# Conditioned attention on one core: batch two is normalised on ScalarE, the first maxima are split ahead of other GpSimd work, and the steps past the last maximum are laid out anew

## What was changed

- Batch two is normalised by ScalarE (a scale by `rstd` and a bias `drop`, which GpSimd computes) instead of by GpSimd; its statistics are taken five blocks earlier.
- GpSimd splits the first pair's maxima ahead of the styling of the weights `ww` and `wu` and of the rest of the demodulation, which go behind it; the squares of the styled weights on ScalarE go to steps 10 to 16. The styled weights lie in the values' buffer of batch two instead of in `AT`.
- From step 118 (`LAG`) on, scores use six PSUM banks (4, 5, 6, 0, 1, 2) instead of three, a step's four score products stand together, the values of the step before are weighed in one go, and the last turn follows the scores of step 118.
- Of the first terms of batch two's eight output tiles two stay in the last steps (120 and 122); six come after the last exponential, ahead of the second terms.
- The last pair's output and sums are moved by two queues, SP's and ScalarE's, with a wait for each half of the columns, and VectorE divides in halves.
- Some events of GpSimd and of the DMA queue stand at other steps, and some waits have semaphores of their own.

```diff
-        wsty = AT[:].rearrange("p g t -> p (g t)")[:, 0:4 * HH * H].rearrange("p (i a h) -> p i a h", i=4, a=HH)
+        wsty = vv[:, TB:TB + 4].rearrange("p i n d -> p i (n d)").rearrange("p i (a h) -> p i a h", a=HH)
...
+        LAG = ALL - (BLOCKS + LEAD) // 2 + 1
         banked = opening + beside_first
         OPEN = len(banked)
         banked.append(("turn", 0))
         for v in range(ALL):
             p, s = divmod(v, STEPS)
-            if s == TURN_AT and p + 1 < PAIRS:
+            if s == TURN_AT and p + 1 < PAIRS and v < LAG:
                 banked.append(("turn", p + 1))
             banked += [("st", v, c, hd) for c in range(C) for hd in range(2)]
             if v in beside:
                 banked.append(beside[v])
+            if s == TURN_AT and p + 1 < PAIRS and v >= LAG:
+                banked.append(("turn", p + 1))
         index = {unit: n for n, unit in enumerate(banked)}
-        bank_of = [ST_BANK + n % 4 if n < OPEN else ST_BANK + (n - OPEN) % ST_BANKS for n in range(len(banked))]
+        FREED = index[("st", LAG, 0, 0)]
+        FREE_BANKS = (4, 5, 6, 0, 1, 2)
+        bank_of = [ST_BANK + n % 4 if n < OPEN else ST_BANK + (n - OPEN) % ST_BANKS if n < FREED else
+                   FREE_BANKS[(n - FREED) % len(FREE_BANKS)] for n in range(len(banked))]
...
+        def last_output(eng, hd):
+
+            eng.wait_ge(pv_free, PAIRS)
+            rows_of = (HG - 2 + hd) * D
+            for c in range(C):
+                row = 32 * (2 * hd + c)
+                eng.dma_start(AT[rows_of:rows_of + D, G - 1, c * 512:(c + 1) * 512],
+                              ob[row:row + D, (PAIRS - 1) % 2]).then_inc(at_last[c], 16)
+            eng.wait_ge(rlast_ready, 1)
+            for c in range(C):
+                row = 32 * (2 * hd + c) + D
+                eng.dma_start(RD[rows_of:rows_of + D, (G - 1) % 2, c * 512:(c + 1) * 512],
+                              rlast[row:row + D]).then_inc(rd_last[c], 16)
...
-                if p == 0:
-                    sp.wait_ge(squared, 2 * B * HH)
...
-            events += [(qk_step(g, m) + 2.0, "pieces", (g, m)) for g in range(1, G) for m in (Q, K)]
+            events += [(qk_step(g, m) + 3.0, "pieces", (g, m)) for g in range(1, G) for m in (Q, K)]
...
-            move_output(PAIRS - 1)
-            sp.wait_ge(rlast_ready, 1)
-            for hd in range(2):
-                for c in range(C):
-                    row = 32 * (2 * hd + c) + D
-                    sp.dma_start(RD[(HG - 2 + hd) * D:(HG - 1 + hd) * D, (G - 1) % 2, c * 512:(c + 1) * 512],
-                                 rlast[row:row + D]).then_inc(rd_last, 16)
+            last_output(sp, 0)
...
+            def demodulate_rest():
+                pool.wait_ge(squared, 2 * B * HH)
+                nc.gpsimd.memset(vv[:, TB:NT, :, D:VW], 1.0).then_inc(v_ones_ready, 1)
+                taken(pool, "sums", V)
+                sums = dsum[:, V:U + 1].rearrange("p w b a -> p (w b a)")
+                nc.gpsimd.tensor_scalar(sums, sums, 1e-8, None, ALU.add).then_inc(dcoef_own, 1)
+                pool.wait_ge(dcoef_own, 1)
+                for b in range(B):
+                    demodulate(V, 3, b)
+                pool.wait_ge(dcoef_ready, 2 * B)
+                pool.wait_ge(s2_loaded, 32)
+                nc.gpsimd.tensor_tensor(vs2[:].rearrange("p b a -> p (b a)"), dcoef[:, V].rearrange("p b a -> p (b a)"),
+                                        s2col[:].rearrange("p b a -> p (b a)"), ALU.mult).then_inc(vs2_ready, 1)
+
+            def shift(k):
+
+                t = slice(k * TB // 2, (k + 1) * TB // 2)
+                pool.wait_ge(rstd_ready, k + 1)
+                nc.gpsimd.tensor_tensor(drop[:, t], mv[:, t, 0], rstd[:, t], ALU.mult).then_inc(drop_own, 1)
+                pool.wait_ge(drop_own, k - B + 1)
+                nc.gpsimd.tensor_tensor(drop[:, t], zeros[:, 0:TB // 2], drop[:, t], ALU.subtract).then_inc(drop_ready, 1)
+
             pool.wait_ge(lo_ready, 4)
-            for b in range(B):
-                pool.wait_ge(s2_spread[b], 16)
-            for n in range(4):
-                style(n, W + n // B, n % B)
             style_tokens(2)
             style_tokens(3)
-            inverse_roots(2)
-            pool.wait_ge(rstd_ready, 3)
-            for t in range(TB, TB + TB // 2):
-                nc.gpsimd.tensor_scalar(X[:, t], X[:, t], mv[:, t, 0:1], rstd[:, t:t + 1],
-                                        ALU.subtract, ALU.mult).then_inc(xhat_ready, 1)
-            inverse_roots(3)
-            pool.wait_ge(rstd_ready, 4)
-            for t in range(TB + TB // 2, NT):
-                nc.gpsimd.tensor_scalar(X[:, t], X[:, t], mv[:, t, 0:1], rstd[:, t:t + 1],
-                                        ALU.subtract, ALU.mult).then_inc(xhat_ready, 1)
-            nc.gpsimd.memset(vv[:, TB:NT, :, D:VW], 1.0).then_inc(v_ones_ready, 1)
...
+            for k in (2, 3):
+                inverse_roots(k)
+                shift(k)
...
-            events = [(qk_step(g, m) + 1.2, "low", (g, m)) for g in range(1, G) for m in (Q, K)]
+            events = [(qk_step(g, m) + 1.8, "low", (g, m)) for g in range(1, G) for m in (Q, K)]
             events += [(block_step(BLOCKS * p + BLOCKS - 1) + 1.0, "max", p) for p in range(PAIRS)]
-            events += [(spread_step(g) + 2.0, "normalise", g) for g in range(G - 1)]
+            events += [(block_step(BLOCKS - 1) + 1.1, "style", n) for n in range(4)]
+            events += [(SQUARES_STEP + 8.0, "demodulate", None)]
+            events += [(spread_step(g) + 4.2, "normalise", g) for g in range(G - 1)]
             events += [(v + 0.9, "add", unit) for v, unit in beside.items() if unit[0] in ("skip", "att")]
             for _, what, v in sorted(events, key=lambda e: e[0]):
                 if what == "low":
                     split_low(*v)
                 if what == "max":
                     split_max(v)
+                if what == "style":
+                    style(v, W + v // B, v % B)
+                if what == "demodulate":
+                    demodulate_rest()
...
-            events += [(block_step(11) + 0.1, "stats", 2), (block_step(13) + 0.1, "stats", 3)]
+            events += [(block_step(6) + 0.1, "stats", 2), (block_step(8) + 0.1, "stats", 3)]
...
-            dve.wait_ge(rd_loaded, 16 * G)
-            dve.wait_ge(rd_last, 64)
-            for i in range(2):
-                dve.wait_ge(ob_moved[i], 80 * PAIRS // 2)
-            nc.vector.tensor_tensor(AT[:, G - 1], AT[:, G - 1], RD[:, (G - 1) % 2], ALU.mult).then_inc(at_ready, 1)
...
-            SQUARES_AT = index[("qk", 1, Q, 1)]
+            def norm_apply(k):
+                act.wait_ge(drop_ready, k - B + 1)
+                for t in range(k * TB // 2, (k + 1) * TB // 2):
+                    nc.scalar.activation(X[:, t], X[:, t], ACT.Identity, scale=rstd[:, t:t + 1],
+                                         bias=drop[:, t:t + 1]).then_inc(xhat_ready, 1)
+
             for n, unit in enumerate(banked):
                 if n == 2:
                     square_styles()
...
                 if unit == ("v", 0):
                     first_stack(1, K, 1, 3)
                     first_stack(1, Q, 1, 4)
-                if SQUARES_AT <= n < SQUARES_AT + 4:
-                    i = n - SQUARES_AT
+                if unit == ("qk", 1, Q, 3):
+                    norm_apply(2)
+                if unit == ("qk", 1, K, 1):
+                    norm_apply(3)
+                if unit[0] == "st" and unit[2:] == (0, 0) and unit[1] in range(SQUARES_STEP, SQUARES_STEP + 8, 2):
+                    i = (unit[1] - SQUARES_STEP) // 2
                     squares(i, W + i // B, i % B)
-                if unit[0] == "st" and unit[2:] == (0, 0) and beside.get(unit[1], unit)[0] == "wu":
-                    scale_weights(*beside[unit[1]][1:])
+                if unit[0] == "st" and unit[2:] == (0, 0) and beside.get(unit[1] + 1, unit)[0] == "wu":
+                    scale_weights(*beside[unit[1] + 1][1:])
...
+            last_output(act, 1)
...
+                elif n >= FREED:
+                    pe.wait_ge(block_taken, N_BLOCKS)
...
+            def first_terms(i):
+                last_tile(i, skip_terms(TB + i) + [att_term(TB + i, 0)], True, False)
...
-            tiles = 0
             for v in range(ALL):
                 p, s = divmod(v, STEPS)
                 n = index[("st", v, 0, 0)]
-                if s == TURN_AT and p + 1 < PAIRS:
+                k = BLOCKS + LEAD + 2 * v
+                turn = s == TURN_AT and p + 1 < PAIRS
+                if turn and v < LAG:
                     fill(n - 1)
-                k = BLOCKS + LEAD + 2 * v
                 fill(n)
                 fill(n + 1)
-                if v in beside:
+                if v >= LAG:
+                    fill(n + 2)
+                    fill(n + 3)
+                    if turn:
+                        fill(n + 4)
+                    weigh_values(v - 1, 0)
```

(42 more changed lines are left out.)

## The program it belongs to

```python
s1, s2 = cond[:, :H], cond[:, H:]
t = x * s1[:, None, :]
mu = mean(t, -1); var = mean((t - mu) ** 2, -1)
t = (t - mu) * rsqrt(var + 1e-5)
dcoef = lambda w, s: rsqrt(einsum('oi,bi->bo', w ** 2, s ** 2) + 1e-8)
q = heads((t @ wq.T) * dcoef(wq, s1)); k = heads((t @ wk.T) * dcoef(wk, s1))
v_flat = (t @ wv.T) * dcoef(wv, s1) * s2
attn = softmax(q @ k.T / sqrt(16))
out = merge(attn @ heads(v_flat)) @ ww.T * dcoef(ww, s2)
skip = v_flat @ wu.T * dcoef(wu, s2)
return x + out + skip
```

## Baseline

| | before |
|---|---|
| time, median of 2 executions | 500.0 us (495.65 and 504.35) |
| profiled execution: its time | 498.17 us |
| profiled execution: its span | 496.3 us |
| TensorE busy (share of the span) | 442.7 us (89%) |
| VectorE busy | 346.9 us (70%) |
| ScalarE busy | 331.5 us (67%) |
| GpSimd busy | 88.9 us (18%) |
| exponentials on ScalarE (L697), mean of one | 597 ns, 512 of them |
| score block products on TensorE (L836), mean of one | 485 ns, 512 of them |
| maxima on VectorE (L549), mean of one | 1222 ns, 256 of them |
| chain that ended last: TensorE, VectorE, GpSimd | 76%, 8%, 6% of the span |

### One profiled run, no edit

One profiled execution on the slowest core, in us unless ns is written; L12 is line 12 of the kernel. 1 busy time (PEld: TensorE's weight loads), 2 busy tenths in 40 slices (PEclk: granted clock), 3 DMA queues, 4 the chain that ended last, 5 costly groups with the idle time before them and its releaser, 6 DMA issues.

```text
span 496.3 us, 8995 instructions
## 1 busy us (share of the span) xinstructions
PE 442.7 (89%) x3570; PEld 217.1 (44%) x3570; DVE 346.9 (70%) x344; ACT 331.5 (67%) x656; POOL 88.9 (18%) x145
## 2 busy tenths in 40 slices
PE   4879917999999999999988899999999999999954
PEld 3645503444444444444444344444444443445523
DVE  6467915778787878787878588878787889940023
ACT  2312503788888777888889778787787788866630
POOL 6207692000202000001012002111111130000000
PEclk9898975899999999999999899999999999989987
DMA  7328906030336420304243204030313120000102
GB/s 215 103 44 279 187 0 256 1 70 9 70 137 208 167 75 9 78 2 118 89 129 118 67 18 109 13 69 9 70 31 94 44 65 6 14 3 15 35 14 93
DMA packets 22263, 38.84 MB, mean 78 GB/s; under 512 B 5550, under 2 KB 14254, under 8 KB 22222
## 3 DMA queue, kind: packets, MB, share of 16 engines
q1 hardware_dynamic: 20478, 37.09, 26.7%
q10 hardware_dynamic: 1744, 1.18, 0.9%
HBM read 19.92 MB, written 14.93 MB: 70 GB/s over the span
## 4 chain that ended last, share of the span: by engine, by line
PE 76%; DVE 8%; POOL 6%; issue 4%; ACT 3%; DMA 3%; SPq 1%; POOLq 0%; DVEq 0%
PE ps L860 25%; PE ps L836 16%; PE ps L818 15%; PE ps L748 12%; DVE mx L549 5%; PE ps L869 4%; ACT ob L640 2%; PE ps L743 2%; DMA Wr<-in_L_cond_q_weight_dram 2%; ACT prob L697 1%; POOL X L407 1%; POOL X L412 1%; PE ps L729 1%; DVE hi L585 1%; PE ps L811 1%
## 5 line engine op out<-in xcount | busy, mean ns | idle before, releaser
L549 DVE TENSOR_REDUCE mx<-ps 128x2 f32<-128x1024 f32 x256 | 311.0, 1222 | 87.6 <-PE ps L836 86.1
L697 ACT ACTIVATE prob<-ps 128x512 f32<-128x512 f32 x512 | 277.1, 597 | 73.2 <-PE ps L818 67.2
L860 PE MATMUL ps<-prob,vv 128*32 128x256 f32 x2048 | 155.7, 395 | 8.4 <-ACT ob L640 7.9
L836 PE MATMUL ps<-kst,qst 48*128 48x512 f32 x512 | 125.6, 485 | 4.6 <-DVE mx L549 3.6
L818 PE MATMUL ps<-qst,kst 51*128 51x512 f32 x512 | 117.2, 439 | 1.4 <-DMA qst<-mT 1.4
L836 PEld LDWEIGHTS ps<-kst,qst 48*128 48x128 f32 x512 | 49.3, 188 | 82.1 <-issue 72.4
L860 PEld LDWEIGHTS ps<-prob,vv 128*32 128x32 f32 x2048 | 47.3, 109 | 81.2 <-issue 29.0
L818 PEld LDWEIGHTS ps<-qst,kst 51*128 51x128 f32 x512 | 61.3, 188 | 34.0 <-ACT prob L697 21.3
L439 POOL TENSOR_TENSOR mpc<-nm,zeros 128x16 bf16<-128x16 f32 x16 | 3.5, 221 | 193.8 <-DVE nm L554 193.8
L748 PE MATMUL ps<-xT,WT 128*128 128x256 f32 (+1 forms) x112 | 34.5, 433 | 0.5 <-DVE xT L527 0.4
L748 PEld LDWEIGHTS ps<-xT,WT 128*128 128x128 f32 x112 | 19.1, 189 | 12.7 <-issue 10.8
(11 more groups left out here) (72 smaller groups left out, 233.6 us busy)
## 6 DMA issues: line engine op xcount, KB each, us to landing
qst<-q_pieces SPq DMA_DIRECT2D x30, 192.0 KB, 3.5
kst<-k_pieces SPq DMA_DIRECT2D x30, 192.0 KB, 4.4
q_pieces<-hi SPq DMA_DIRECT2D x4, 1024.0 KB, 4.2
k_pieces<-hi SPq DMA_DIRECT2D x4, 1024.0 KB, 5.4
X<-in_x_dram SPq DMA_DIRECT2D x4, 512.0 KB, 8.1
q_pieces<-lo SPq DMA_DIRECT2D x4, 512.0 KB, 5.0
k_pieces<-lo SPq DMA_DIRECT2D x4, 512.0 KB, 6.3
AT<-ob SPq DMA_DIRECT2D x64, 32.0 KB
```

The lines of the kernel that those rows point to most:

```text
L549: nc.vector.tensor_reduce(mx[:, p % 2, 2 * r:2 * r + 2], ps[:, bank:bank + 2], AX.X, ALU.max).then_inc(block_taken, 1)
L697: last = nc.scalar.activation(prob[:, v % 4, c, hd], ps[:, bank], ACT.Exp, scale=SCALE)
L836: last = nc.tensor.matmul(ps[:, 2 * (k % 2) + hd], qst[rows(hd, HEAD_ROWS), p % SLOTS, qt * P:(qt + 1) * P].bitcast(F32R), kst[rows(hd, HE ...
L860: last = nc.tensor.matmul(ps[row:row + VW, PV_BANK, col], vv[:, b * TB + s, 2 * (p % (HH * PG)) + hd], prob[:, v % 4, c, hd, col], start=( ...
```

## A guess before measuring

TensorE was taken to bound the kernel through most of its span, untouched by the change. The terms 12 + 2 - 1 + 10 + 1 = 24 us off 498.2 gave about 474 us, 8 times in 10 between 465 and 483.

## Measured

Change in run time: -5.0%.

The changed kernel takes 473.5 us (median of 11 executions, 468.97 to 476.31) against 500.1 us (median of 10): 0.9501 of the time before, 95% interval 0.9449 to 0.9553. The profiled execution has a span of 471.4 us, 24.9 less than before. TensorE's busy time hardly differs (440.4 us against 442.7); its share of the span rises because the span is shorter.

What follows compares the result with a forecast made beforehand.

Steps and rivals of the forecast that it cites:

- First weights about 12 us earlier: Opening: with GpSimd free at 60 us, the turn follows TensorE's last projection at once; first weights start about 12 us earlier.
- A shorter wait gives back 2 us more: Opening, 80 to 100 us: clock of 0.71 after the long wait; a shorter wait should return another 2 us or so.
- The shift of the first weights counts in full: Opening: the whole earlier start of the first weights, 12 us, entered the sum as time saved.
- The squares on ScalarE in the main stretch cost 1 us: Steps 10 to 16: squares come back on ScalarE, some 4 us on an engine with slack, charged at 1 us.
- Past the last maximum 10 us: Last steps: six tiles moved out, ScalarE's exponentials bound a step at 2.4 us instead of 3.67; about 10 us less.
- The last gap gives 1 us: End: six tiles fill 8.9 us of TensorE's idle gap; closing products (5.33 us) run at full clock, about 1 us less.

Runs made afterwards that it cites:

- The opening's part alone: Kernel before with batch two normalised on ScalarE, first maxima split at once, styles, squares and demodulation later; tail unchanged: 486.2 us, ratio 0.9763.
- the tail's part alone: Kernel before with six banks from step 118, later last turn, six first terms in the last gap, last moves on two queues: 485.6 us, ratio 0.9700.

## Looking back

### Why the prediction was right, and where its terms were off

The forecast was 474 us, between 465 and 483, the measured median 473.5, 0.9501 of before (0.9449 to 0.9553). The main cause of the gain is that two waits are gone which lay outside the long stretch where TensorE is the limit. One was for GpSimd's late split of the first maxima: the first weights (the first scores of the steps, of which the exponential makes the attention weights) start at 67.8 us instead of 80.0. The other was ScalarE's, between its exponentials in the last ten steps: with six of the output tiles' first terms moved out and six PSUM banks in place of three it is nearly gone, and from the last maxima to the last output copy it takes 28.1 us instead of 39.1. The opening's part alone, put into the kernel before, took 486.2 us, the tail's part alone 485.6, and each shortened its own stretch as in the whole change (11.4 and 14.1 us; the whole change 10.7 and 14.0).

1. *First weights about 12 us earlier, because GpSimd splits the first maxima as soon as they are there.* Right: 12.2 us, and counted from the first maxima 8.2 us instead of 20.2. What makes it is the order of GpSimd's work together with the earlier statistics, not ScalarE's help. With the normalisation given back to GpSimd and the rest of the change kept, its eight passes ended at 57.7 us, before the maxima were there (58.0), and the kernel took 470.4 us, 0.9445 of before (interval 0.9322 to 0.9567), no more than the changed one. With the late statistics of before as well, so that only the order was changed, the first weights came 12.3 us behind the maxima. ScalarE's help with late statistics was not tried.

2. *A shorter wait gives back 2 us more, because less runs at half clock.* Wrong in sign; this is the step that failed. The prediction took the half-speed stretch for a consequence of the wait's length. In the profile the clock fell to half (the lower level of 1.2 and 2.4 GHz) between 66 and 68 us in both kernels: before, after some 4 us without any product; after, at 67.4 us, when TensorE had been busy for 1.3 of the last 3.5 us, in the second of two waits of 1.1 and 1.5 us. It rose again at about 91.4 us before, 11.4 us behind the first weights, and at 84.4 after, 16.6 us behind them. So more useful work ran at half speed than before, and the stretch from the first weights to the first output copy grew from 29.2 to 31.3 us. Extra products in the two waits ahead of the first weights kept the granted clock at 1.00, and this stretch fell to 25.3 us, the whole kernel to 467.6 us (0.9359 of before, 0.9260 to 0.9459; all four executions are faster than the fastest of the change). With 25.3 us as the price of this work at full speed, the fall of the clock cost the changed kernel 6.0 us and, by the same price as an estimate, the old one 3.9: of the 12.2 us that the earlier start brought, 2.1 went back in these two profiled executions. The size varies. Three other traces with the new start took 30.5 to 30.6 us for the stretch, and with the tail's part alone, whose start is the old one, it took 26.7, since there the clock rose 5.1 us behind the first weights. In no trace with this early start did the shorter wait give anything back. Nor is the half-speed stretch as long in every execution: the changed kernel's fastest (468.97 us) has a mean granted clock of 0.988 over its 466.9 us, 5.6 us of clock lost in all, less than the 8.5 us that 17.0 us at half speed make in the profiled one. The Trainium skill's page "TensorE: Matmul & The Clock Gate" (Part 1, What's actually happening) says that the throttled clock is the default and that activity releases it; the run with the extra products agrees in that activity kept it at full speed. No row here tells why the clock rose after 11.4 us of weights and scores in one kernel and after 16.6 in the other.

3. *The shift of the first weights counts in full.* Not on top of the clock. With the statistics late and GpSimd normalising, the first weights started 12.3 us behind the first maxima instead of 8.2, and still the first output was copied 39.5 us behind them in both; the clock rose 6.7 us behind the first weights in one and 16.6 in the other. That kernel took 0.9472 of before (0.9427 to 0.9518), not distinguishable from the change. The last 4 us of the earlier start were worth nothing against the profiled execution of the change, and 0.7 to 0.9 us against three other traces with the early start (38.7 to 38.8 us).

4. *The squares on ScalarE in the main stretch cost 1 us.* Nothing was lost: from the first output copy to the last maxima it took 329.4 us, 0.7 less than before. TensorE kept the pace there: from 110 to 428 us it was busy for 310.4 of the 318 us, before for 307.8.

5. *Past the last maximum 10 us, by a step of 2.4 us in place of 3.67.* Right in sum (10.9), off in its parts. The 2.4 was four times the mean record of an exponential (0.597 us); in one piece twenty of them took 9.90 us, so a step is 1.98 us. The Trainium skill's page "ScalarE: Activation LUTs" (What ACT_TABLE_LOAD costs) says that activations which follow one another directly overlap by about 93 ns; the trace of before agrees, where four in one piece take 2.08 us with records of about 0.594, so that one follows the other every 0.495. In the piece of twenty the records are longer (median 0.706 us) and overlap more. Against that, the two steps which still carry first terms are longer. The prediction did not price the banks by themselves: with three banks and the tiles moved out all the same, a step took 2.61 us, ScalarE waited 0.54 us in each, and the stretch was 31.6 us at full clock. With six banks it is 26.5 us in two traces at full clock, and 28.1 in the profiled execution of the change, where the granted clock was 0.83 from 430 to 440 us (before, 0.83 from 440 to 450). So about 5 of the 10.9 us belong to the banks, and the rest to the order of the work. No whole time shows this: with three banks the kernel took 476.9 us, 0.9467 of before (0.9406 to 0.9527), no worse a ratio than the change's.

6. *The last gap gives 1 us: first terms fill a wait that stays as long, and the closing products run at full clock.* It gave 3.1. The six first terms were to fill 8.9 us, by 1.49 us a tile; one behind the other, first and second terms together took 11.44 us (52 products), where before TensorE stood idle for 9.1 us and then needed 5.33. The granted clock was 1.00 while they ran (456.5 to 468), against 0.69 for the closing products before (487.5 to 492.85), which is where part of the gain lies, as forecast.

That the sum came so near is luck, since the misses cancel: the clock was 4.1 us worse than forecast, the squares 1.7, the last steps 0.9 and the gap 2.1 better, and the start 0.2.

What stays open: why the first maxima came at 57.8 to 64.8 us in the profiled executions of these kernels. Where they came late (61.9 and 64.8), the granted clock was 0.50 over 40 to 50 us; where they came at 57.8 to 58.2 it was 0.83, but it was 0.83 also in the kernel before, where they came at 59.8. In the profiled execution of the change they came at 59.7, at a clock of 0.66; in three other traces with the early start the first weights began at 66.0 to 66.4 us, 13.6 to 14.1 earlier than before. That the profiled execution came to the forecast 12 is in part chance. No run here was made on that.

### What to carry to other kernels

When an earlier start moves work into a place where TensorE has just had short waits, read the granted clock over the new place before counting the whole shift as gain; 48 dropped products in two waits of 1.1 and 1.5 us were worth 6 us here. An engine with 18% busy share can hold the whole kernel by the order of its queue: look at when its input was ready and when it began, and move what isn't needed yet behind it before moving work to another engine. Where an engine's own pace is to set a step, give it enough buffers that its instructions run in one piece, and price the step by such a run, not by the mean record. Compare such stretches only where the granted clock is the same: 3.5 us became 5.1 here.

### What the runs showed of the hardware that was not expected

After the clock fell, the time from the first weights to its rise differed widely: 11.4 us in the kernel before, 16.6 in the changed one, 15.3 with GpSimd normalising (66.15 to 81.4 us), 6.7 with late statistics, and 5.1 with the tail's part alone, whose start is that of the kernel before. Exponentials of 128 x 512 took 0.495 us each when twenty ran in one piece (9.90 us), against a mean record of 0.602 us in the same kernel and a median of 0.706 in that run itself. A pass of ScalarE that normalises a 128 x 256 tile with a scale and a bias for each partition has a record of 0.588 us; four in one piece took 2.06 us.
